# VectorE empties filler banks ahead of late score banks; TensorE skips filler by an account and adds products of zeros

**Profiler page.** One profiled execution on the slowest core, in us unless ns is written; L12 is line 12 of the kernel. 1 busy time (PEld: TensorE's weight loads), 2 busy tenths in 40 slices (PEclk: granted clock), 3 DMA queues, 4 the chain that ended last, 5 costly groups with the idle time before them and its releaser, 6 DMA issues. The chain is left out here.

```text
span 2646.8 us, 26601 instructions; the slowest of 8 cores (2637.2 to 2646.8 us)
## 1 busy us (share of the span) xinstructions
PE 2140.6 (81%) x10039; PEld 731.9 (28%) x10160; DVE 1011.1 (38%) x2502; ACT 1955.6 (74%) x2709; POOL 150.3 (6%) x202
## 2 busy tenths in 40 slices
PE   5877777777877877787778787887877599999998
PEld 2221111221111212211112121110111256666665
DVE  4224444445443444444434444443434312221221
ACT  2998999889999988999999889999999411111111
POOL 0000000000000000000010000000000101111101
PEclk9776686768686757676767667665555599999999
DMA  9999999999999999999930000012000269998995
GB/s 199 130 110 110 120 122 120 126 121 119 118 123 123 121 122 118 121 118 119 121 45 20 1 20 6 15 52 90 12 1 12 66 235 302 300 312 274 304 294 140
DMA packets 38860, 329.61 MB, mean 125 GB/s; under 512 B 8712, under 2 KB 9544, under 8 KB 26432
## 3 DMA queue, kind: packets, MB, share of 16 engines
q0 software_dynamic: 16000, 156.41, 50.1%
q1 hardware_dynamic: 22000, 171.30, 19.4%
q10 hardware_dynamic: 720, 0.08, 0.0%
HBM read 449.05 MB, written 157.63 MB: 229 GB/s over the span
## 5 line engine op out<-in xcount | busy, mean ns | idle before, releaser
L516 PE MATMUL PS<-AR 64*128 64x512 bf16 x3864 | 1103.9, 527 | 338.1 <-ACT EB L665 152.7
L665 ACT ACTIVATE EA<-PS 128x1536 bf16<-128x1536 f32 x580 | 870.6, 1501 | 77.3 <-PE PS L516 76.6
L665 ACT ACTIVATE EB<-PS 128x1536 bf16<-128x1536 f32 x580 | 870.2, 1500 | 59.2 <-PE PS L516 58.5
L516 PEld LDWEIGHTS PS<-AR 64*128 64x128 bf16 x3864 | 156.0, 101 | 992.3 <-ACT EB L665 407.7
L713 ACT ACTIVATE AR<-PS,PROD 128x320 bf16<-128x320 f32 x128 | 67.5, 527 | 453.8 <-PE PS L613 453.8
L733 DVE TENSOR_SCALAR_CACHE_REDUCE YV<-PS 128x512 f32<-128x512 f32 x232 | 160.4, 691 | 590.5 <-PE PS L528 586.8
L324 PE MATMUL PS<-XLT,WR 128*128 128x512 bf16 x710 | 291.3, 482 | 37.9 <-DVE VB L858 11.4
L590 PE MATMUL PS<-WR,AR 128*128 128x512 bf16 (+1 forms) x1223 | 226.3, 380 | 7.7 <-issue 7.1
L613 PE MATMUL PS<-AR,WR 128*128 128x0 bf16 x1600 | 179.0, 275 | 0.5 <-DVE AR L1010 0.5
L736 DVE SCALAR_TENSOR_TENSOR YV<-YV 128x512 f32<-128x512 f32 x232 | 160.6, 692 | 8.1
L737 DVE SCALAR_TENSOR_TENSOR YV<-YV 128x512 f32<-128x512 f32 x232 | 160.5, 692 | 7.9
(11 more groups left out here) (134 smaller groups left out, 1312.9 us busy)
## 6 DMA issues: line engine op xcount, KB each, us to landing
w1b<-w1t POOLq DMA_DIRECT2D x64, 1024.0 KB, 19.6
w2b<-w2t POOLq DMA_DIRECT2D x64, 1024.0 KB, 19.5
WR<-w2b SPq DMA_DIRECT2D x26, 2048.0 KB, 12.3
WR<-w1b SPq DMA_DIRECT2D x25, 2048.0 KB, 12.6
XA<-w1b SPq DMA_DIRECT2D x7, 2048.0 KB, 11.7
XA<-w2b SPq DMA_DIRECT2D x6, 2048.0 KB, 15.4
XA<-x SPq DMA_DIRECT2D x16, 512.0 KB, 52.9
XR<-x SPq DMA_DIRECT2D x16, 512.0 KB, 57.5
```

The source lines that it names most:

```text
L516: mm = e.matmul(PS[:, (n % 2) * 4 + i, :], kb[w % 2][hp:hp + 64, gb // 2, t0 * P:(t0 + 1) * P], QB[w % 2][hp:hp + 64, ga // 2, :], start=T ...
L665: e.activation(EO[n % 2][:, 0:size * 512], scores, AF.Exp, accum_out=ZC[:, w % 2, r, i:i + 1]).then_inc(aE, 1)
```

**Old kernel.**

| what | value |
|---|---|
| time, median of 3 runs | 2652.31 us |
| the profiled execution, time | 2648.58 us |
| the profiled execution, span of the slowest core | 2646.8 us |
| spans of the 8 cores | 2637.2 to 2646.8 us |
| mean granted TensorE clock of a core | 0.743 to 0.756 |
| TensorE busy | 2140.6 us (81%) |
| ScalarE busy | 1955.6 us (74%) |
| VectorE busy | 1011.1 us (38%) |

**Task.**

```python
def attention(X, ...):                       # n=4, l=2048, 16 heads, d=64
    Q = (X @ W_q + b_q) * scale; K = (X @ W_k + b_k) * scale; V = X @ W_v + b_v
    Q, K, V = (t.reshape(n, heads, l, d) for t in (Q, K, V))   # a plain reshape
    scores = jnp.einsum('neax,nebx->neab', Q, K)
    A = jax.nn.softmax(scores, axis=2)       # sums run over the queries a
    diag = jnp.diagonal(A, axis1=2, axis2=3)
    return (diag[..., None] * V).reshape(n, l, hid) @ W_o + b_o

def ffn(x, ...):                             # 8 experts, 1024 -> 4096 -> 1024
    expert_idx = jnp.argmax(x @ Wr.T + br, axis=-1)
    h = relu(x @ W1[e].T + b1[e]); y = h @ W2[e].T + b2[e]     # e: the token's own expert

x = x + attention(layernorm(x), ...)
x = x + ffn(layernorm(x), ...)
```

**Change tried.** On VectorE, `bank` first takes the power sums of the score banks that were issued up to the end of the group before, and then only those issued at least 2 slots before the end of the group at hand; later ones come after the group. On TensorE, `ends` keeps an account, in microseconds and at the time the program is written, of when VectorE will be free, and a slot starts no new group where the account has the filler bank busy. The allowance of a slot of three banks goes from 1.5 to 1.65. Where the filler of past slots falls short of 1.75 products a slot, a product of the identity with zeros is written to the first score bank of the slot just ahead of its scores, which overwrite it. One wait for the zeros is added at the start.

```diff
--- before.py
+++ after.py
@@ -53,7 +53,7 @@
...
-SPARE = {3: 1.5, 4: 2.5}
+SPARE = {3: 1.65, 4: 2.5}
@@ -86,6 +86,10 @@
...
 PLAIN = (18, 2, 2, 2)
 VBANK = 3
+STEADY = 1.75
+SLOT_US, SUMS_US, LEAD = 1.42, 2.2, 2
 ALL_BANKS = (7, 6, 5, 4, 3, 2, 1, 0)
 ONE_BANK = (7,)
@@ -247,7 +251,7 @@
...
         MARK = {}
-        VBEFORE = []
+        GROUPS, VSLOTS = [], []
         def wait_piece(e, u):
@@ -273,6 +277,7 @@
...
         def _(e):
             ring, base, kM, nX = ALL_BANKS, 0, 0, 0
+            n, vector_free, bank_free, waiting = 0, 0.0, 0.0, []
             def bank():
@@ -282,9 +287,23 @@
...
                 return ring[(kM - 1 - base) % len(ring)]
-            def ends():
-                VBEFORE.append(nX)
+            def ends(takes, then=0.0):
+                nonlocal vector_free, bank_free
+                GROUPS.append((n, nX))
+                for at in waiting:
+                    if n - at >= LEAD:
+                        vector_free = max(vector_free, at * SLOT_US) + SUMS_US
+                bank_free = max(vector_free, n * SLOT_US) + takes
+                vector_free = bank_free + then
+                for at in waiting:
+                    if n - at < LEAD:
+                        vector_free += SUMS_US
+                waiting.clear()
             def new_ring(banks):
...
@@ -480,16 +499,16 @@
...
                 e.matmul(PS[:, b, 8:16], ONEB[:], MASK[:, 4 * w + t, :],
                          start=True, stop=True).then_inc(pM, 1)
-                ends()
+                ends(0.4, 1.0)
                 yield 1
             e.wait_ge(sINA, N_INA)
+            e.wait_ge(vI, 1)
             for _ in chain(*[xlt(0, i) for i in range(4)], *[proj(0, 0, c) for c in range(6)],
                            proj(0, 1, 0), proj(0, 0, 6), swap_k(0, 0), diag(0, 0), proj(0, 0, 7)):
                 pass
             new_ring(ONE_BANK)
-            n = 0
             for w in range(NR):
                 if w == 0:
...
@@ -497,7 +516,7 @@
...
                     first = tail(w - 1, 3, w, 0)
                 fill = chain(first, *[tail(w, t, w, t + 1) for t in range(3)])
-                spare, hold = 0.0, 0
+                spare, hold, owed = 0.0, 0, 0.0
                 for r in range(64):
                     t0, gb = divmod(r, NG)
...
@@ -510,6 +529,9 @@
...
                         if size == 4 and nX > 0:
                             e.wait_ge(vX, nX)
+                        while owed >= 1.0:
+                            e.matmul(PS[:, (n % 2) * 4, :], IDB[:], ZERO[:], start=True, stop=True)
+                            owed -= 1.0
                         for i in range(size):
                             hp = (ga % 2) * 64
...
@@ -531,12 +553,14 @@
...
                             ga += 1
                             nX += 1
+                            VSLOTS.append(n)
+                            waiting.append(n)
                         spare = min(spare + SPARE[size], SPARE[size] + 1.0)
-                        begun = False
+                        begun, used = False, 0
                         while spare > 0 and r >= hold:
                             cost = next(fill, 0)
                             if cost is None:
-                                if begun:
+                                if begun or bank_free > n * SLOT_US + 0.3:
                                     break
                             elif cost < 0:
...
@@ -544,7 +568,9 @@
...
                             else:
                                 spare -= cost
+                                used += cost
                                 begun = True
+                        owed = min(max(owed + STEADY * size / 3.0 - used, -1.0), 2.5)
                 for _ in fill:
                     pass
...
@@ -745,7 +771,10 @@
...
                 nonlocal kM
-                power_sums_to(VBEFORE[kM])
+                end, _ = GROUPS[kM]
+                if kM > 0:
+                    power_sums_to(GROUPS[kM - 1][1])
+                power_sums_to(sum(1 for at in VSLOTS[:GROUPS[kM][1]] if end - at >= LEAD))
                 kM += 1
                 e.wait_ge(pM, kM)
                 return ring[(kM - 1 - base) % len(ring)]
```

More of the change, by code:

```diff
@@ L312, in xlt @@
                 mm.then_inc(pM, 1)
-                ends()
+                ends(0.7)
                 MARK["xlt", w, tc] = kM
@@ L328, in proj @@
                 mm.then_inc(pM, 1)
-                ends()
+                ends(0.75, 0.7 if g == 1 else 0.0)
                 MARK["qkv"[g], w, mc] = kM
@@ L355, in diag @@
                 mm.then_inc(pM, 1)
-                ends()
+                ends(0.4, 1.4)
                 MARK["d", w, c] = kM
@@ L368, in bound @@
                          start=True, stop=True).then_inc(pM, 1)
-                ends()
+                ends(0.3, 0.6)
                 MARK["b", w] = kM
@@ L406, in router_sums @@
                 mm.then_inc(pM, 1)
-                ends()
+                ends(0.2)
                 yield 1
@@ L445, in tail @@
                     mm.then_inc(pM, 1)
-                    ends()
+                    ends(0.7, 0.7)
                     yield 1
@@ L460, in tail @@
                     mm.then_inc(pM, 1)
-                    ends()
+                    ends(0.7, 2.2 if hh == 1 else 0.0)
                     yield 2
@@ L472, in tail @@
                 mm.then_inc(pM, 1)
-                ends()
+                ends(0.5, 1.8)
                 MARK["lg", w, t] = kM
```

**Effect.** Change in run time: -1.0%.

| | before | after |
|---|---|---|
| time, median | 2655.06 us (4 runs; 2652.31 us over the 3 that are compared) | 2627.32 us (4 runs) |
| ratio, 95% interval | | 0.990 (0.988 to 0.993) |
| span of the slowest core | 2646.8 us | 2628.0 us |
| granted TensorE clock, mean of a core | 0.743 to 0.756 | 0.874 to 0.885 |

The change is worth some 26 us (1%), under a third of the 85 us that were forecast.

What follows compares the result with a forecast made beforehand. ScalarE's exponentials were taken to bound the score stage, with 135 us of waits for TensorE to be won. 90 us back less about 5 given back made 2652 - 85 = 2567 us, range 2495 to 2640.

Steps and rivals of the forecast that it cites:

- ScalarE's slot of 1.43 us is the floor, and its 135 us of waits for scores are what can be won.: Score stage: ScalarE's exponential takes 1.43 us a slot and stays; only its 135 us waiting for TensorE's scores can be won.
- At the high clock 1.75 products fit into a slot.: TensorE's score slots: three scores plus 1.75 products take 0.95 us at the high clock, within ScalarE's 1.43 us.
- A steadier TensorE holds the high clock over most of the stage.: Score stage: with fewer hold-ups and thin slots filled with zeros, TensorE was expected to hold the high clock mostly.
- Two thirds of the 135 us come back, 90 us, and zeros and held-back filler give back about 5.: ScalarE's waits in the score stage: 90 us won, about 5 us lost again to zeros and held-back filler.
- The expert stage is unchanged.: The expert stage was expected to add nothing to the forecast and take nothing from it.
- Against it: if the clock stays low, zeros make the slot 1.7 us.: Score slots at low clock: 0.3 us over the floor, about 2750 us total; slower by over 2% given chance 0.11.

**Why the gain was a third of the forecast.**

The main cause: the products of zeros cost more than the clock that they buy. The same change without them took 2586.8 us, 0.974 of the kernel before, against 0.990 with them. The gain that was measured comes from the new order on VectorE (alone about 2607 us, in two runs, against 2652) and from the account with the larger allowance of filler (some 20 us more, the two not parted); the zeros took 40 of these 66 us back. Added to the kernel before and nothing else, they made it slower too, 2665.4 us, 1.005 of it.

Point by point:

- *ScalarE's slot of 1.43 us is the floor, and its 135 us of waits for scores are what can be won.* Right. The waits went from 135 to 108 us and the time from 2652 to 2627 us; without the zeros they are 77 us at 2587 us.
- *At the high clock 1.75 products fit into a slot.* Right. In 1250 us at the high clock ScalarE was idle 2.0 us.
- *A steadier TensorE holds the high clock over most of the stage.* It did, and by the zeros alone: the mean clock rose from about 0.75 to 0.88, and the time at the low clock fell from 1222 to 532 us on core 2. Fewer hold-ups did next to nothing for the clock: without the zeros TensorE waited 29.6 us for VectorE in place of 99.9, and the clock was 0.76. The page "TensorE: Matmul & The Clock Gate" of the Trainium skill (Part 1, What's actually happening) says that activity releases the throttle; with zeros of 512 columns the traces agree, 0.75 to 0.88, and with as many of 256 columns the clock stayed at 0.76.
- *Two thirds of the 135 us come back, 90 us, and zeros and held-back filler give back about 5.* This failed, in the term for the zeros. With them ScalarE has 56.8 us of gaps in which a product of zeros stands ahead of the scores, and 63.5 us of other gaps; without them there are 85.2 us of gaps in all. By this split the clock saves 22 us and the zeros cost 57, 35 net in the gaps and 40 in the time. So where 5 us were put, up to 57 belong. The net 40 is what two kernels that differ only in the zeros measured; the 57 and the 22 hang on counting each gap with zeros wholly to them. The 90 for the order, the account and the clock together were too high by less: the gaps without zeros went from 142.5 to 63.5, 79 us.
- *The expert stage is unchanged.* Right. From the last exponential to the end core 2 took 566 us before and 570 after.
- *Against it: if the clock stays low, zeros make the slot 1.7 us.* The mechanism was right and the condition too narrow. It needs no clock that stays low throughout: the 532 us that remained low were enough, in which a slot with two zeros took ScalarE 2.29 us in place of 1.43. With zeros of half the width, where the clock stayed at 0.76, the kernel took 86 us more than without zeros, 2672.5 us, 0.7% over the kernel before.

What misled the sum was reading the low clock as the cause of the waits. In the kernel before, ScalarE lost 10% of the time at the low clock, where filler or a hold-up by VectorE came on top; in slots with scores alone it lost nothing (busy 20.00 of 20 us at 0.50), since 1.03 us fit into 1.43. Without the zeros the kernel still spent 1125 us at the low clock (core 7), and ScalarE was idle for 67 us of them, 6%; with them it was idle for 17% of 532 us. Zeros are made where there is little filler, often in slots that needed no higher clock, and each of them stands between ScalarE's release of the banks and the next scores. With the old order the clock was worth more, 45 us by the same split, and the zeros cost 62; their effect on the time there was 13 us of loss. The likely reason, argued and not shown by itself: there TensorE had to catch up after more hold-ups, and with most of them (99.9 to 42.0 us by the order alone) went half of what a higher clock could give back.

Still open: what lets the clock fall. Many falls come at the same rounds in each window of tokens (on core 2 all 19 of the second window come again in the third). Few follow a hold-up: 11 of 67 have an idle stretch of TensorE of over 1 us in the 5 us ahead of them. Others come in slots in which TensorE is busy about half the time (0.47, 0.60 and 0.37 of successive microseconds ahead of one). With groups held back in every slot in which the account has the bank busy, and 20.5 us of hold-ups left, the clock fell 68 times. It wasn't tried to write the zeros where they need not wait for ScalarE, so their place and their number are not parted.

**What to carry to other kernels.**

Before you spend work on an engine's clock, sort the stage by clock and ask what the engine that sets the end loses at each level: a low clock costs only where the slower engine misses its slot. Activity made to hold a clock must run in time that is idle anyway; placed behind the release of a buffer and ahead of the work that the limiting engine waits for, it is on the path, and here it was dearest where it had failed to hold the clock. Where a pacing engine waits on an in-order helper, the order of the helper's work can be the cheaper thing to change: here it gave some 45 us with no added work.

**What the runs showed of the hardware that was not expected.**

- Zeros of 256 columns, as many as those of 512, left the granted clock at 0.76, as without any. In this stretch, core 6, TensorE's records cover 90.3 of 100 us and the granted clock is 0.57, with little filler and zeros of 256 columns:

```profile
1900.00:2000.00 100.00, 90.32 (x319) 16.45 (x321) 30.72 (x74) 94.18 (x128) 0.00 (x0) 0.57 0.02 6
```

- After a fall of the clock TensorE was busy for 6 us and more at 0.50 without a rise (the window 1030 to 1036 us after, 6.00 of 6 us busy). Zeros of full width more than halved the low time (1222 to 532 us) and not the number of falls (66 and 67): they shortened the low stretches (the longest from 113 to 27 us) and did not prevent them.
